# Last chunk of a cross network's layer 3 and MLP: one pass of 128 rows, or two halves of 64

## The edit

For the last chunk alone, layer 3 and the three MLP layers are done in two halves of 64 rows. Each half has four banks of its own. TensorE does the first half's layer 3 right behind the last tile, then the last tile's gram product, MLP1's parts from sum1 and the dense inputs for both halves, the second half's layer 3, and then MLP1, MLP2 and MLP3, each for the one half and then the other. ScalarE follows in the same order. The filler matmul `keep_busy(1)` of `finish` is gone. The relu, copy and matmul helpers left out below do the same operations as before on 64 columns.

```diff
@@ the banks of the last chunk's layer 3 and MLP, one set for each half
+        end_banks = [(aux, ybank[0], ybank[1], ybank[2]), (ybank[3], l1bank, ybank[4], gbank)]
@@ SyncE
-            sp.wait_ge(aux_drained, mlp3_use(NCH - 1) + 1)
+            sp.wait_ge(end_y_ready, 2)
@@ TensorE
+            def end_columns(h):
+                return slice(h * HALF, (h + 1) * HALF)
+
+            def end_layer3(c, h):
+                first = gram_rows(c)[0][0] + h * HALF
+                for f in range(F0):
+                    last = nc.tensor.matmul(end_banks[h][0][:, 0:HALF], w3[:, f, :], gram[:, f, first:first + HALF],
+                                            start=(f == 0), stop=(f == F0 - 1))
+                last.then_inc(end_l3_full, 1)
+
+            def end_mlp1_sums(c, h):
+                bank, rows1 = end_banks[h][1], end_columns(h)
+                for i in range(4):
+                    out, cols = bank[:, i * HALF:(i + 1) * HALF], slice(i * 128, (i + 1) * 128)
+                    nc.tensor.matmul(out, wt1[:, 0, cols], sum1[:, c, rows1], start=(i == 0), stop=False)
+                    nc.tensor.matmul(out, wt1d[:, cols], denseT[:, c * CH + h * HALF:c * CH + (h + 1) * HALF],
+                                     start=False, stop=False)
+
+            def end_mlp1(h):
+                bank, rows1 = end_banks[h][1], end_columns(h)
+                pe.wait_ge(end_sum2_ready, h + 1)
+                for i in range(4):
+                    nc.tensor.matmul(bank[:, i * HALF:(i + 1) * HALF], wt1[:, 1, i * 128:(i + 1) * 128],
+                                     sum2[:, rows1], start=False, stop=False)
+                pe.wait_ge(end_s3_ready, h + 1)
+                for i in range(4):
+                    last = nc.tensor.matmul(bank[:, i * HALF:(i + 1) * HALF], wt1[:, 2, i * 128:(i + 1) * 128],
+                                            s3[:, rows1], start=False, stop=(i == 3))
+                last.then_inc(end_mlp1_full, 1)
+
+            def end_mlp2(h):
+                ...
+            def end_mlp3(h):
+                ...
             def finish(c):
+                pe.wait_ge(gram_drained, c * TPC + TPC // 2)
+                take_aux(l3_use(c))
+                end_layer3(c, 0)
+                pe.wait_ge(gram_drained, NCH * TPC - 1)
+                gram_product(NCH * TPC - 1)
                 pe.wait_ge(l1_drained, after_group(NGROUPS - 1))
-                mlp1_sum1(c, l1bank)
-                mlp1_dense(c, l1bank)
-                pe.wait_ge(gram_drained, NCH * TPC - 1)
-                keep_busy(1)
-                gram_product(NCH * TPC - 1)
-                layer3(c, range(F0))
-                pe.wait_ge(aux_drained, l3_use(c) + 1)
-                mlp1_rest(c, l1bank).then_inc(mlp1_full, 1)
-                pe.wait_ge(mlp1_drained, 1)
-                mlp2(c)
-                mlp3(c)
+                end_mlp1_sums(c, 0)
+                end_mlp1_sums(c, 1)
+                pe.wait_ge(gram_drained, NCH * TPC)
+                end_layer3(c, 1)
+                end_mlp1(0)
+                end_mlp1(1)
+                end_mlp2(0)
+                end_mlp2(1)
+                end_mlp3(0)
+                end_mlp3(1)
@@ ScalarE
+            def end_h1(h):
+                act.wait_ge(end_mlp1_full, h + 1)
+                for i in range(4):
+                    last = nc.scalar.activation(h1[:, i, h * HALF:(h + 1) * HALF],
+                                                end_banks[h][1][:, i * HALF:(i + 1) * HALF], ACT.Relu,
+                                                bias=bt1[:, i:i + 1])
+                last.then_inc(end_h1_ready, 1)
...
             def finish(c):
+                end_sum2(c, 0)
+                end_s3(0)
                 act.wait_ge(gram_ready, NCH * TPC)
                 gram_out(NCH * TPC - 1)
-                layer3(c)
-                mlp1(c, l1bank, mlp1_full, 1, mlp1_drained)
-                mlp2(c)
-                mlp3(c)
+                end_sum2(c, 1)
+                end_s3(1)
+                end_h1(0)
+                end_h1(1)
+                end_h2(0)
+                end_h2(1)
+                end_y(c, 0)
+                end_y(c, 1)
```

More of the change, by code:

```diff
@@ L87 @@
 W2_PIECES = 3
+HALF = CH // 2
 def step_of(q):
@@ L108, in mlp2_use @@
 def mlp2_use(c):
-    return c * 4 + 2 - (c == NCH - 1)
+    return c * 4 + 2
 def mlp3_use(c):
-    return c * 4 + 3 - (c == NCH - 1)
+    return c * 4 + 3
 def build(nc, t):
@@ L203, in build @@
         aux_full, aux_drained = sem("aux_full"), sem("aux_drained")
-        mlp1_full, mlp1_drained = sem("mlp1_full"), sem("mlp1_drained")
+        end_l3_full, end_sum2_ready, end_s3_ready = sem("end_l3_full"), sem("end_sum2_ready"), sem("end_s3_ready")
+        end_mlp1_full, end_h1_ready = sem("end_mlp1_full"), sem("end_h1_ready")
+        end_mlp2_full, end_h2_ready = sem("end_mlp2_full"), sem("end_h2_ready")
+        end_mlp3_full, end_y_ready = sem("end_mlp3_full"), sem("end_y_ready")
         out_done = sem("out_done")
@@ new lines, in end_mlp2 @@
+            def end_mlp2(h):
+                bank, rows1 = end_banks[h][2], end_columns(h)
+                pe.wait_ge(end_h1_ready, h + 1)
+                for i in range(2):
+                    for k in range(4):
+                        last = nc.tensor.matmul(bank[:, i * HALF:(i + 1) * HALF], wt2[:, k, i * 128:(i + 1) * 128],
+                                                h1[:, k, rows1], start=(k == 0), stop=(k == 3))
+                last.then_inc(end_mlp2_full, 1)
+            def end_mlp3(h):
+                bank, rows1 = end_banks[h][3], end_columns(h)
+                pe.wait_ge(end_h2_ready, h + 1)
+                for k in range(2):
+                    last = nc.tensor.matmul(bank[0:1, 0:HALF], wt3[:, k:k + 1], h2[:, k, rows1],
+                                            start=(k == 0), stop=(k == 1))
+                last.then_inc(end_mlp3_full, 1)
@@ L763, in _, with end_sum2, end_s3, end_h2 @@
             unit_layer1(0)
+            def end_sum2(c, h):
+                rows1, first = slice(h * HALF, (h + 1) * HALF), gram_rows(c)[0][0] + h * HALF
+                act.wait_ge(gram_drained, c * TPC + TPC // 2 * (h + 1))
+                nc.scalar.copy(sum2[:, rows1], gram[:, F0, first:first + HALF]).then_inc(end_sum2_ready, 1)
+            def end_s3(h):
+                act.wait_ge(end_l3_full, h + 1)
+                nc.scalar.copy(s3[:, h * HALF:(h + 1) * HALF], end_banks[h][0][:, 0:HALF]).then_inc(end_s3_ready, 1)
+            def end_h1(h):
[5 more added lines that the diff above has]
+                last.then_inc(end_h1_ready, 1)
+            def end_h2(h):
+                act.wait_ge(end_mlp2_full, h + 1)
+                for i in range(2):
+                    last = nc.scalar.activation(h2[:, i, h * HALF:(h + 1) * HALF],
+                                                end_banks[h][2][:, i * HALF:(i + 1) * HALF], ACT.Relu,
+                                                bias=bt2[:, i:i + 1])
+                last.then_inc(end_h2_ready, 1)
+            def end_y(c, h):
+                act.wait_ge(end_mlp3_full, h + 1)
+                nc.scalar.copy(y[:, c * CH + h * HALF:c * CH + (h + 1) * HALF], end_banks[h][3][0:1, 0:HALF]
+                               ).then_inc(end_y_ready, 1)
             def finish(c):
+                end_sum2(c, 0)
+                end_s3(0)
                 act.wait_ge(gram_ready, NCH * TPC)
                 gram_out(NCH * TPC - 1)
-                layer3(c)
-                mlp1(c, l1bank, mlp1_full, 1, mlp1_drained)
-                mlp2(c)
-                mlp3(c)
+                end_sum2(c, 1)
[6 more added lines that the diff above has]
+                end_y(c, 1)
             for T in range(NCH * TPC):
```

## What the kernel has to compute

```python
# B = 512 rows, F0 = 39 features of D = 16; e = 39 embedding rows gathered by id: (B, 39, 16)
x0 = xk = e
outs = []
for W in [f0, f1, f2]:                        # (39*39, 128), (128*39, 128), (128*39, 128)
    z = einsum('bfd,bgd->bfgd', x0, xk).reshape(B, -1, 16)
    xk = einsum('bpd,pm->bmd', z, W)          # a layer's output, (B, 128, 16)
    outs.append(xk)
z = concatenate(outs, axis=1).sum(-1)         # (B, 384)
h = concatenate([z, dense_ctx], axis=1)       # (B, 400)
h = maximum(h @ W_top1 + b_top1, 0)           # 512
h = maximum(h @ W_top2 + b_top2, 0)           # 256
y = h @ W_top3                                # (B, 1)
```

## Where the time went without the edit

| | us |
|---|---|
| median of 3 runs | 675.76 |
| lowest, highest | 675.38, 677.70 |
| profiled execution, its own time | 677.16 |
| its span | 675.4 |
| TensorE busy (share of the span) | 646.7 (96%) |
| VectorE | 522.1 (77%) |
| ScalarE | 490.5 (73%) |
| GpSimd | 436.6 (65%) |

### One profiled run, no edit

One profiled execution on the slowest core, in us unless ns is written; L12 is line 12 of the kernel. 1 busy time (PEld: TensorE's weight loads), 2 busy tenths in 40 slices (PEclk: granted clock), 3 DMA queues, 4 the chain that ended last, 5 costly groups with the idle time before them and its releaser, 6 DMA issues.

```text
span 675.4 us, 10889 instructions
## 1 busy us (share of the span) xinstructions
PE 646.7 (96%) x2894; PEld 497.3 (74%) x2894; DVE 522.1 (77%) x1326; ACT 490.5 (73%) x1677; POOL 436.6 (65%) x421
## 2 busy tenths in 40 slices
PE   2798799999999999999999999999999999999997
PEld 1585477777777777778777777877777777777876
DVE  4198789888786978877896888878797887977770
ACT  2186478788886777777887767868787877778871
POOL 6738787887976775865878676666768762442210
PEclk9599999999999999999999999999999999999999
DMA  8232416540404031130402213030221303000000
GB/s 209 35 98 63 114 26 200 151 113 10 115 9 114 7 78 48 23 102 8 115 5 58 68 24 101 13 112 3 53 73 24 103 12 111 1 6 1 2 0 1
DMA packets 61996, 40.69 MB, mean 60 GB/s; under 512 B 36021, under 2 KB 47075, under 8 KB 61934
## 3 DMA queue, kind: packets, MB, share of 16 engines
q1 hardware_dynamic: 51423, 35.29, 19.0%
q10 hardware_dynamic: 5391, 3.37, 1.9%
q0 software_dynamic: 5120, 1.32, 1.9%
HBM read 9.99 MB, written 1.31 MB: 17 GB/s over the span
## 4 chain that ended last, share of the span: by engine, by line
PE 88%; DMA 3%; POOL 3%; ACT 2%; DVE 1%; issue 1%; SPq 1%; DVEq 0%; POOLq 0%; ACTq 0%
PE ybank L513 20%; PE ybank L515 20%; PE ybank L514 20%; PE l1bank L472 12%; PE gbank L489 5%; PE aux L561 5%; POOL rows L344 2%; PE aux L588 1%; ACT prod L698 1%; PE ybank L437 1%; PE l1bank L443 1%; PE gbank L418 1%; DMA unit_ids<-in_unit_ids 1%; POOL unit_rows L333 1%; DMA unit_rows<-in_table,unit_row_ids 1%
## 5 line engine op out<-in xcount | busy, mean ns | idle before, releaser
L698 ACT ACTIVATE prod<-ybank,x0pos 128x128 f32<-128x128 f32 x1536 | 416.7, 384 | 72.4 <-PE ybank L515 43.8
L513 PE MATMUL ybank<-w2h,x1h 128*128 128x512 f32 (+1 forms) x640 | 262.3, 410 | 5.4 <-DVE scaled L904 2.8
L904 DVE SCALAR_TENSOR_TENSOR scaled<-ybank,x0pos,scaled 128x128 f32<-128x128 f32 x704 | 199.2, 343 | 79.6 <-PE ybank L515 78.9
L515 PE MATMUL ybank<-w2h,x1l 128*128 128x512 f32 (+1 forms) x640 | 246.9, 386 | 0.0
L514 PE MATMUL ybank<-w2l,x1h 128*128 128x512 f32 (+1 forms) x640 | 246.3, 385 | 0.0
L344 POOL DMA_INDIRECT rows<-in_table,row_ids x150 | 172.2, 1148 | 38.7 <-issue 32.9
L363 POOL TENSOR_TENSOR both<-scaled,added 128x512 f32<-128x512 f32 x63 | 81.6, 1295 | 157.3 <-DVE added L910 157.0
L910 DVE TENSOR_TENSOR added<-prod,added 128x512 f32<-128x512 f32 x192 | 146.2, 761 | 7.6 <-ACT prod L698 6.0
L513 PEld LDWEIGHTS ybank<-w2h,x1h 128*128 128x128 f32 x640 | 120.3, 188 | 35.3 <-DVE scaled L904 6.3
L514 PEld LDWEIGHTS ybank<-w2l,x1h 128*128 128x128 f32 x640 | 120.3, 188 | 25.4
L515 PEld LDWEIGHTS ybank<-w2h,x1l 128*128 128x128 f32 x640 | 120.0, 188 | 23.3
(11 more groups left out here) (78 smaller groups left out, 243.0 us busy)
## 6 DMA issues: line engine op xcount, KB each, us to landing
pairs<-x0per SPq DMA_DIRECT2D x75, 234.0 KB
factor<-x0per SPq DMA_DIRECT2D x45, 78.0 KB
gram<-in_f ACTq DMA_DIRECT2D x3, 832.0 KB, 10.2
rows<-in_table,row_ids POOLq DMA_INDIRECT x150
x0per<-x0per SPq DMA_DIRECT2D x30, 78.0 KB
pairs<-x0per SPq DMA_DIRECT2D x15, 156.0 KB
x0diag<-x0pos SPq DMA_DIRECT2D x120, 10.0 KB
bounce<-rows SPq DMA_DIRECT2D x15, 80.0 KB, 1.6
```

What stands on the lines that cost most here:

```text
L513: nc.tensor.matmul(out, x1h[:, p, pos], high, start=True, stop=False)
L515: nc.tensor.matmul(out, x1l[:, p, pos], high, start=False, stop=True).then_inc(y_ready, 1)
L698: done = nc.scalar.activation(prod[:, n % PRODS, j * M:(j + 1) * M], ybank[q % RING][:, j * M:(j + 1) * M], ACT.Copy, scale=x0pos[:, p, i, ...
L904: last = nc.vector.scalar_tensor_tensor(out=scaled[:, slot, cols], in0=ybank[q % RING][:, cols], scalar=x0pos[:, p, i, f:f + 1], in1=start ...
```

## Forecast, written ahead of the run

One serial chain through TensorE and ScalarE behind the last tile bounds it; at 0.066 us a record its terms end near 670.9 instead of 673.80, so 675.76 - 2.9 = 672.9 us, range 671.4 to 674.9.

## Timing with the edit

Slower: a run takes 4.1% more time than it did.

| | before | after |
|---|---|---|
| median, us | 675.89 (6 runs) | 702.87 (6 runs) |
| lowest, highest | 675.26, 677.70 | 702.60, 705.19 |
| span of the profiled execution | 675.4 | 701.0 |
| its mean granted TensorE clock | 0.987 | 0.973 |
| from the first matmul behind the last tile to the end of the copy of y | 21.56 | 48.55 |

The kernel became slower: the ratio of after to before is 1.0407, with a 95% interval of 1.0391 to 1.0423. The last line holds all of it: 48.55 - 21.56 = 26.99 us, and the medians differ by 26.98. That line is the measure used from here on ("the end stretch"), since the starts of two executions differ by a microsecond or two for reasons ahead of the change.

What follows compares the result with a forecast made beforehand.

Steps and rivals of the forecast that it cites:

- The place: Behind the last tile only: one chain through TensorE and ScalarE, serial up to the copy of y, ending at 673.80 us before.
- The gap of 5.3 us ahead of layer 3: Between TensorE issuing the last tile's products (652.24 us) and layer 3's start (657.53); half of layer 3 was to fill it.
- The price of a record: Layer 3 and MLP on TensorE: 0.066 us per 64-column record, against 0.113 before, with twice as many records.
- four short transposes: Price evidence: transposes of 39 columns with 128-column loads, at 0.07 us per matmul and 0.06 per load.
- The forecast's sum: Behind the last tile: terms from layer 3's first half at 652.3 us to the copy's end near 670.9, 2.9 under before.
- way to the other side: About 224 records on the new path at 0.09 us cost 5.4 us more, ending near 678.3; slower had chance 0.05.
- The path through the MLP: Behind MLP1's first half (1.05 us): ScalarE's two relu halves, 0.95 each, to about 668.4; then MLP2's second half, 1.05.
- The clock: TensorE behind the last tile: the prediction had no term for a change of clock.
- The sums: TensorE behind the last gram product: 32 records, 2.1 us, ending at 660.1, with the copy of gram (0.69) hidden under them.

## Afterwards

### Why the prediction was wrong

The forecast was 672.9 us in a range of 671.4 to 674.9, that is 2.9 us gained; measured were 702.87 us, 26.98 lost. The place was read rightly: all of the difference lies behind the last tile, in one chain on TensorE and ScalarE. From the first matmul behind the last tile to the end of the copy of y ("the end stretch") the kernel before took 21.56 us and the changed one 48.55. The gap of 5.3 us ahead of layer 3, in which the last x2 is folded, its gram product made and copied, was real, though TensorE was not idle in it: it did MLP1's sums and a filler matmul there. Four steps failed.

**The price of a record.** A float32 matmul leaves two records in the trace, each a weight load and a matmul. The forecast took 0.066 us for a record of 64 columns with its load of 128, between half of layer 3's 0.113 and the 0.06 to 0.07 at which four short transposes came. Measured was 0.112, at full clock. The transposes were the wrong witness: 64 of them left 64 matmul records in the trace, one each, where the 156 matmuls of layer 3 left 312, so they are another operation in another form: their loads of 128 columns came 0.06 us apart, those of layer 3 0.112. And halving 0.113 assumed that the columns streamed set the pace. With each matmul streaming its 64 columns twice, layer 3's first half took 8.87 us against 8.82; with only 64 of the 128 weight columns loaded it took 4.76. So the weight load sets the pace at 0.112 us. That 128 columns are just what fits under it shows in the last matmuls of the kernel before, whose loads have one column:

```profile
672.91 0.60 PE L595 MATMUL aux<-h,wt 128*1 128x128 f32 x4 [0.72 <-ACT h L750]
```

With 0.27 us for the last record, these 128 columns pass at (0.60 - 0.27) / 3 = 0.11 us a record. "TensorE: Matmul & The Clock Gate" of the Trainium skill, section "LDWEIGHTS (loading the stationary operand)", has the load grow with its columns and not with its rows, as P / 1.2 ns; for 128 columns that would be an estimate of 107 ns, and for 64 of 53 ns. Layer 3's records agree with 112 and 59; the loads of the transposes, 128 columns every 60 ns, do not, and for them the measurement decides.

The forecast's sum had about 224 records on the path. At 0.112 us each they cost 10 us more, and it would have read 683; the halved kernel with grouped sums and columns streamed twice, at full clock throughout, measured 685.69. The forecast had this as its way to the other side, at 0.09 us and 678.3, but held a slower kernel for no likelier than 0.05.

**The path through the MLP.** The forecast had ScalarE next on the path behind MLP1's first half, with two halves of relus, an estimated 0.95 us each. At 0.112 us a record, TensorE needs 16 x 0.112 = 1.8 us for each half of MLP1, and the relus of a half, 0.93 us, hide under it. In the halved kernel at full clock TensorE ran the 64 records of MLP1 and MLP2 behind layer 3 from 675.91 to 683.22 us, 7.3 us, without a wait for ScalarE; at the lower clock the changed kernel did the same. In the forecast's sum that is 32 more records (3.6 us) in place of the 2.05 us for the relus and the hand-over, which brings its 683 to an estimated 685.

**The clock.** This step was absent: the sum had full clock to the end. It is the largest part of the loss. The granted clock fell from the 2.4 GHz level to the 1.2 GHz level at 663.4 us, in the second half of layer 3 each record took 0.214 us, and MLP1 and MLP2 ran at the same pace; TensorE had no idle time in that stretch. What it had done before the clock fell was 12.6 us of matmuls with 64 columns behind each load of 128, but for the two records of the last gram product. With the sums grouped by kind, the clock fell as well, 13.6 us into the end stretch; with the sums grouped and the columns streamed twice it stayed at 1.00, and the end stretch shrank from 44.96 to 31.05 us. Those 13.9 us are the clock's, and the medians say 15.3 (701.01 against 685.69 us). The alternation of operands in the sums lowers the clock too: with the columns streamed twice and the sums left alternating it fell at about 667.5 us and came back 7 us later, and the end stretch was 36.47 us. Putting the removed filler matmul back gave 704.71 us, with the clock falling as before, so its removal was no cause. The same page of the Trainium skill, section "What's actually happening", says that a monitor sets the clock by how busy TensorE has recently been. The busy time of the profile does not tell that here: it was 100% in the stretches around the clock's fall and equally in the kernel that kept the clock, and what differed between those two was the columns streamed.

**The sums.** The forecast priced MLP1's 32 early records at 2.1 us. In the changed kernel they took 7.3 us (660.07 to 667.38). The record's price gives 32 x 0.112 = 3.6 us of it. The change also made 128-row and 16-row operands alternate, which made a pair of records 0.36 us at full clock in place of 0.22: 0.14 us for each of 16 changes of kind, an estimated 2.2 us. The rest, about 1.5 us, is the lower clock from 663.4 on. Grouping the sums, which leaves 4 changes, took 3.6 us off the end stretch (48.55 to 44.96), the clock falling later included.

The whole loss, from the end stretches of four kernels (profiled executions; the changed one 48.55, its sums grouped 44.96, grouped and streamed twice 31.05, only layer 3 in halves 26.97, before 21.56):

| step undone | us |
|---|---|
| alternation of operands in the sums, with its effect on the clock | 3.6 |
| the rest of the clock at its lower level (columns streamed twice) | 13.9 |
| MLP in halves, at full clock | 4.1 |
| layer 3 in halves, at full clock | 5.4 |
| sum | 27.0 |

The first two shares depend on the order in which the steps are undone: with the columns streamed twice first, the clock gives back 12.1 us (48.55 to 36.47) and grouping the sums then 5.4. The 17.5 us of both together do not.

The main cause is therefore one fact with two bills: each load of 128 weight columns serves 64 rows where it served 128. The work takes twice the loads (9.5 us after what the filled gap gave back), and with half the columns streamed behind each load TensorE's clock fell to half (12 to 14 us). The early half of layer 3 alone, the part meant to fill a gap of 5.3 us, took 8.9 us, and the kernel with only layer 3 in halves, its columns streamed twice, took 683.17 us against 676.68 for before on the same chip.

### What to carry to other kernels

Ahead of cutting a matmul's columns to gain overlap, compare its pace with that of its weight load: once the load sets the pace, a half costs as much as the whole, and the split doubles the work. To price a narrow matmul, take a record of the same operation and the same weight shape, or time one; another kind of short matmul is no stand-in. After any change on TensorE look at the granted clock and not only at the busy share, since an engine that is busy throughout with narrow matmuls can be put on half its clock; if narrow matmuls behind wide loads can't be avoided, streaming the same columns twice cost next to nothing here (8.87 us against 8.82 for 78 records) and gave back 10 us by itself and 15 with the sums grouped by kind.

### What the runs showed of the hardware that was not expected

- The clock fell at 100% busy. With 64 columns behind each load of 128 it stayed at 1.00 through layer 3's first half (8.82 us), fell later, and then stayed at 0.50 through the second half (16.90 us) to the end. It came back where more columns were streamed in the time: in the kernel with the columns streamed twice, about 4 us into layer 3's second half; in the one with 64 weight columns, about 3 us into it.
- At the lower clock the weight load slowed too: 0.214 us a record against 0.112. The last matmuls of the MLP, with a load of one column, then started 0.107 us apart for 64 columns, where at full clock 64 columns had taken 0.055 (in the kernel with 64 weight columns in layer 3) and 128 columns 0.108 (in the kernel before); so there the streaming set the pace, and it slowed by the same factor.
- Alternating operands of 128 and of 16 rows made a pair of records take 0.36 us instead of 0.22 with 64 columns, and 0.415 instead of 0.23 with 128. It is the change from one kind to the other that costs: in the grouped sums with 64 columns the first two records of each group behind the first took 0.20 and 0.16 us and all others 0.112. Why the change costs wasn't tried.
- How far the columns can be cut ahead of the clock's fall wasn't tried: only 64 and 128 were run.
